# All blocks of the second attention in two rounded parts, on orders of their own

### Which function is being tuned?

```python
x = x + 0.5 * ffn(layernorm(x))      # router: softmax over 32 experts, top 8, renormalised;
x = x + attn(layernorm(x))           #   per expert silu(x Wg) * (x Wu), then Wd (I = 96, H = 256)
x = x + 0.5 * ffn(layernorm(x))
# attn: q of 16 heads, k and v of 4 (HD = 16), rope, causal softmax
scores = jnp.einsum('bhqd,bhkd->bhqk', q, k) * scale
attn = jax.nn.softmax(jnp.where(causal, scores, jnp.finfo(scores.dtype).min), axis=-1)
y = jnp.einsum('bhqk,bhkd->bhqd', attn, v)       # x is (4, 512, 256), fp32
```

### Which lines change?

`IN_ONE` goes: all 16 blocks of the second attention take two exponentials, a remainder on VectorE and two fp32r matmuls. All four lists of steps are new, over the whole kernel. In the attention's stretch the eight new `lo` steps enter `DVE_ORDER`, and some FFN steps stand elsewhere (`("up", 2)` now behind the first `st`, `("begin up", 4)` ahead of the last `back`). The starting matmuls `warm` are spread out more.

```diff
-IN_ONE = [(2, 0, 0), (2, 0, 2), (2, 1, 0), (2, 1, 2), (2, 2, 0), (2, 2, 2), (2, 3, 0), (2, 3, 2)]
...
-                    pe.wait_ge(*is_prob(at))
+                    pe.wait_ge(prob_done, q + 1)
...
-                    p_hi, p, p_lo = prob_of(at)
-                    if at in IN_ONE:
-                        nc.tensor.matmul(dst, v.bitcast(F32), p, start=new, stop=done).then_inc(av_done, 1)
-                    else:
-                        nc.tensor.matmul(dst, v, p_hi, start=new, stop=False)
-                        nc.tensor.matmul(dst, v, p_lo, start=False, stop=done).then_inc(av_done, 1)
+                    p_hi, _, p_lo = prob_of(at)
+                    nc.tensor.matmul(dst, v, p_hi, start=new, stop=False)
+                    nc.tensor.matmul(dst, v, p_lo, start=False, stop=done).then_inc(av_done, 1)
...
-                    if at in IN_ONE:
-                        nc.scalar.activation(p, src[:], ACT.Exp, scale=SCALE, bias=bias).then_inc(free, 1)
-                    else:
-                        nc.scalar.activation(p_hi, src[:], ACT.Exp, scale=SCALE, bias=bias)
-                        nc.scalar.activation(p, src[:], ACT.Exp, scale=SCALE, bias=bias).then_inc(free, 1)
+                    nc.scalar.activation(p_hi, src[:], ACT.Exp, scale=SCALE, bias=bias)
+                    nc.scalar.activation(p, src[:], ACT.Exp, scale=SCALE, bias=bias).then_inc(free, 1)
```

PE_ORDER, a cut of the second attention:

```diff
-    ("s", 2, 8), ("qt", 2, 0, 1), ("s", 2, 9), ("s", 2, 10), ("st", 2, 0, 0), ("down", 0), ("st", 2, 0, 1), ("st", 2, 0, 2), ("s", 2, 11),
-    ("av", 2, 0, 0), ("hidden", 2), ("st", 2, 0, 3), ("s", 2, 12), ("begin down", 1), ("av", 2, 0, 1), ("s", 2, 13), ("st", 2, 1, 0), ("s", 2, 14),
...
-    ("av", 2, 2, 3), ("st", 2, 3, 1), ("st", 2, 3, 2), ("back", 2, 0), ("av", 2, 3, 0), ("st", 2, 3, 3), ("hidden", 3), ("av", 2, 3, 1), ("down", 1),
-    ("av", 2, 3, 2), ("av", 2, 3, 3), ("begin down", 2), ("back", 2, 1), ("begin up", 4), ("down", 2), ("turn", "y", 2), ("up", 4), ("proj", 2),
+    ("s", 2, 8), ("s", 2, 9), ("gate", 3), ("qt", 2, 0, 1), ("s", 2, 10), ("st", 2, 0, 0), ("s", 2, 11), ("down", 0), ("st", 2, 0, 1),
+    ("st", 2, 0, 2), ("up", 2), ("st", 2, 0, 3), ("av", 2, 0, 0), ("s", 2, 12), ("hidden", 2), ("st", 2, 1, 0), ("av", 2, 0, 1), ("s", 2, 13),
...
+    ("av", 2, 2, 1), ("st", 2, 3, 1), ("av", 2, 2, 2), ("st", 2, 3, 2), ("av", 2, 2, 3), ("down", 1), ("st", 2, 3, 3), ("av", 2, 3, 0), ("gate", 5),
+    ("begin down", 2), ("av", 2, 3, 1), ("av", 2, 3, 2), ("back", 2, 0), ("av", 2, 3, 3), ("begin up", 4), ("back", 2, 1), ("up", 4), ("down", 2),
```

More of the change, by code:

```diff
@@ L82 @@
 PE_ORDER = [
-    ("warm", 0), ("warm", 1), ("warm", 2), ("warm", 3), ("warm", 4), ("warm", 5), ("warm", 6), ("warm", 7), ("warm", 8), ("warm", 9), ("warm", 10),
-    ("warm", 11), ("warm", 12), ("turn", "1", 0), ("warm", 15), ("warm", 16), ("part", 0), ("warm", 13), ("warm", 14), ("turn", "1", 1), ("warm", 17),
[11 rows of a table removed]
-    ("turn", "2", 1), ("U", 23), ("begin gate", 0), ("logit", "2", 1), ("D", 21), ("gate", 0), ("D", 22), ("D", 23), ("begin gate", 1), ("gate", 1),
-    ("begin up", 0), ("turn", "a", 2), ("up", 0), ("turn", "a", 3), ("qkv", 2), ("qkv", 3), ("hidden", 0), ("begin gate", 2), ("begin up", 1),
[8 rows of a table removed]
@@ L106 @@
-    ("av", 2, 3, 2), ("av", 2, 3, 3), ("begin down", 2), ("back", 2, 1), ("begin up", 4), ("down", 2), ("turn", "y", 2), ("up", 4), ("proj", 2),
-    ("begin up", 5), ("up", 5), ("hidden", 4), ("begin down", 3), ("turn", "2", 2), ("down", 3), ("begin gate", 6), ("hidden", 5), ("logit", "2", 2),
-    ("gate", 6), ("begin down", 4), ("begin up", 6), ("down", 4), ("begin gate", 7), ("gate", 7), ("begin down", 5), ("up", 6), ("down", 5),
-    ("begin gate", 8), ("hidden", 6), ("gate", 8), ("begin up", 7), ("up", 7), ("begin gate", 9), ("gate", 9), ("hidden", 7), ("begin up", 8),
@@ L110 @@
-    ("up", 8), ("begin down", 6), ("down", 6), ("begin up", 9), ("begin gate", 10), ("hidden", 8), ("gate", 10), ("begin down", 7), ("up", 9),
-    ("down", 7), ("begin down", 8), ("begin up", 10), ("begin gate", 11), ("hidden", 9), ("up", 10), ("gate", 11), ("down", 8), ("hidden", 10),
-    ("begin up", 11), ("up", 11), ("begin down", 9), ("down", 9), ("hidden", 11), ("begin down", 10), ("down", 10), ("begin down", 11), ("down", 11),
+    ("warm", 0), ("warm", 1), ("turn", "1", 0), ("warm", 2), ("warm", 3), ("part", 0), ("warm", 4), ("warm", 5), ("warm", 6), ("turn", "1", 1),
@@ new lines @@
+    ("warm", 7), ("warm", 8), ("part", 1), ("warm", 9), ("logits", 0), ("warm", 10), ("warm", 11), ("warm", 12), ("G", 0), ("warm", 13), ("warm", 14),
[12 rows of a table added]
+    ("begin gate", 1), ("up", 0), ("gate", 1), ("turn", "a", 2), ("turn", "a", 3), ("qkv", 2), ("hidden", 0), ("begin up", 1), ("up", 1),
[8 rows of a table added]
+    ("begin down", 2), ("av", 2, 3, 1), ("av", 2, 3, 2), ("back", 2, 0), ("av", 2, 3, 3), ("begin up", 4), ("back", 2, 1), ("up", 4), ("down", 2),
+    ("turn", "y", 2), ("proj", 2), ("begin down", 3), ("begin up", 5), ("hidden", 4), ("up", 5), ("turn", "2", 2), ("down", 3), ("begin gate", 6),
@@ new lines @@
+    ("gate", 6), ("logit", "2", 2), ("begin down", 4), ("begin up", 6), ("hidden", 5), ("begin gate", 7), ("gate", 7), ("down", 4), ("up", 6),
+    ("begin down", 5), ("begin gate", 8), ("gate", 8), ("hidden", 6), ("begin up", 7), ("up", 7), ("down", 5), ("begin gate", 9), ("gate", 9),
+    ("hidden", 7), ("begin up", 8), ("up", 8), ("begin down", 6), ("down", 6), ("begin down", 7), ("begin up", 9), ("begin gate", 10), ("hidden", 8),
+    ("gate", 10), ("down", 7), ("up", 9), ("begin gate", 11), ("begin up", 10), ("hidden", 9), ("up", 10), ("gate", 11), ("begin down", 8),
@@ L113 @@
+    ("begin up", 11), ("down", 8), ("up", 11), ("hidden", 10), ("begin down", 9), ("down", 9), ("hidden", 11), ("begin down", 10), ("down", 10),
+    ("begin down", 11), ("down", 11),
 ]
 ACT_ORDER = [
-    ("first hi", 2), ("whole", "1", 0), ("turn", "1", 0), ("whole", "1", 1), ("split hi", 1), ("split hi", 2), ("tops", 0), ("turn", "1", 1),
-    ("split hi", 3), ("split hi", 4), ("silu", 0), ("split hi", 5), ("spread", 0), ("split hi", 6), ("split hi", 7), ("hi it", 0), ("silu", 1),
-    ("split hi", 8), ("first hi", 0), ("split hi", 9), ("silu", 2), ("split hi", 10), ("first hi", 1), ("silu", 3), ("split hi", 11), ("hi it", 1),
@@ L119 @@
-    ("table", "silu"), ("split hi", 12), ("split hi", 13), ("hi it", 2), ("silu", 4), ("split hi", 14), ("split hi", 15), ("silu", 5),
[4 rows of a table removed]
-    ("tanh", 14), ("turn", "a", 1), ("qkv", 0), ("ksplit", 0), ("qkv", 1), ("hi it", 13), ("kt", 0), ("split hi", 25), ("qsplit", 1, 0),
[5 rows of a table removed]
-    ("hidden", 0), ("ksplit", 2), ("qkv", 3), ("qsplit", 2, 0), ("qsplit", 2, 1), ("kt", 2), ("ksplit", 3), ("gate", 2), ("qt", 2, 0, 0), ("kt", 3),
[3 rows of a table removed]
-    ("turn", "y", 2), ("turn", "2", 2), ("hidden", 4), ("whole", "2", 2), ("top", "2", 2), ("hidden", 5), ("gate", 6), ("gate", 7), ("hidden", 6),
@@ L135 @@
-    ("gate", 8), ("gate", 9), ("hidden", 7), ("hidden", 8), ("gate", 10), ("hidden", 9), ("gate", 11), ("hidden", 10), ("hidden", 11),
+    ("whole", "1", 0), ("whole", "1", 1), ("turn", "1", 0), ("turn", "1", 1), ("split hi", 1), ("first hi", 2), ("split hi", 2), ("split hi", 3),
+    ("tops", 0), ("silu", 0), ("split hi", 4), ("table", "silu"), ("first hi", 0), ("split hi", 5), ("split hi", 6), ("silu", 1), ("spread", 0),
[5 rows of a table added]
+    ("tops", 1), ("tanh", 12), ("spread", 1), ("tanh", 13), ("turn", "a", 0), ("hi it", 12), ("turn", "a", 1), ("table", "exp"), ("qkv", 0),
[5 rows of a table added]
@@ new lines @@
+    ("gate", 0), ("top", "2", 1), ("gate", 1), ("turn", "a", 2), ("turn", "a", 3), ("qkv", 2), ("ksplit", 2), ("qsplit", 2, 0), ("qkv", 3), ("kt", 2),
+    ("qsplit", 2, 1), ("ksplit", 3), ("gate", 2), ("qt", 2, 0, 0), ("hidden", 0), ("kt", 3), ("qt", 2, 1, 0), ("hidden", 1), ("qt", 2, 0, 1),
+    ("e", 2, 0, 0), ("e", 2, 0, 1), ("e", 2, 0, 2), ("gate", 3), ("e", 2, 0, 3), ("e", 2, 1, 0), ("hidden", 2), ("e", 2, 1, 1), ("e", 2, 1, 2),
+    ("gate", 4), ("qt", 2, 1, 1), ("e", 2, 1, 3), ("e", 2, 2, 0), ("e", 2, 2, 1), ("gather", 2, 0), ("e", 2, 2, 2), ("e", 2, 2, 3), ("e", 2, 3, 0),
@@ L136 @@
+    ("e", 2, 3, 1), ("e", 2, 3, 2), ("e", 2, 3, 3), ("gate", 5), ("gather", 2, 1), ("hidden", 3), ("turn", "y", 2), ("turn", "2", 2), ("hidden", 4),
+    ("whole", "2", 2), ("gate", 6), ("top", "2", 2), ("hidden", 5), ("gate", 7), ("gate", 8), ("hidden", 6), ("hidden", 7), ("gate", 9),
+    ("hidden", 8), ("gate", 10), ("hidden", 9), ("gate", 11), ("hidden", 10), ("hidden", 11),
 ]
 DVE_ORDER = [
-    ("stats", "1", 0), ("norm", "1", 0), ("stats", "1", 1), ("turn", "1", 0), ("norm", "1", 1), ("tops", 0), ("split lo", 2), ("turn", "1", 1),
[16 rows of a table removed]
@@ L156 @@
-    ("stats", "a", 3), ("norm", "a", 2), ("norm", "a", 3), ("turn", "a", 2), ("up", 0), ("gated", 1), ("turn", "a", 3), ("qkv", 2), ("ksplit", 2),
```

(18 more changed lines are left out.)

### What did one profiled run look like?

The page is one execution under the profiler, slowest core; times in us unless marked ns, Lnnn a source line. Parts: engine busy times, 40 slices in busy tenths (PEclk is TensorE's granted clock), DMA queues, the critical chain, the costliest instruction groups (busy, mean ns, idle before and its releaser), DMA issues.

```text
span 225.2 us, 4009 instructions; the slowest of 8 cores (223.9 to 225.2 us)
## 1 busy us (share of the span) xinstructions
PE 215.1 (95%) x1470; PEld 186.0 (83%) x1470; DVE 146.6 (65%) x362; ACT 107.1 (48%) x216; POOL 75.9 (34%) x66
## 2 busy tenths in 40 slices
PE   7898899999999999999999997999999989999995
PEld 2587899999999999999899995667656677878884
DVE  1389895656568788684687577798845455553451
ACT  2398579633451593473932422642777712322220
POOL 8239798985004332222222304220012020242220
PEclk9999999999999999999999999999999999999999
DMA  6999996000000000000001000000000000000000
GB/s 146 285 327 319 326 338 200 1 3 0 0 3 0 0 4 0 3 0 0 3 0 48 0 4 1 0 3 0 0 0 0 3 1 0 3 0 0 23 3 25
DMA packets 5492, 11.67 MB, mean 52 GB/s; under 512 B 736, under 2 KB 2144, under 8 KB 5472
## 3 DMA queue, kind: packets, MB, share of 16 engines
q1 hardware_dynamic: 5040, 11.14, 15.8%
q10 hardware_dynamic: 432, 0.26, 0.6%
HBM read 11.14 MB, written 0.26 MB: 51 GB/s over the span
## 4 chain that ended last, share of the span: by engine, by line
PE 82%; DVE 9%; DMA 3%; issue 2%; DVEq 2%; ACT 1%; SPq 1%; POOL 0%
PE acc L560 5%; PE acc L561 5%; PE acc L562 5%; PE g_ps L470 5%; PE g_ps L471 4%; PE g_ps L472 4%; PE bank L451 4%; PE acc L684 3%; DMA w_in<-in_w 3%; PE bank L660 3%; PE acc L495 2%; PE acc L496 2%; PE g_ps L458 2%; PE acc L497 2%; PE bank L653 2%
## 5 line engine op out<-in xcount | busy, mean ns | idle before, releaser
L1085 POOL TENSOR_TENSOR hid<-hid,R 128x512 f32<-128x512 f32 x12 | 15.5, 1288 | 65.6 <-DVE hid L882 51.3
L1066 POOL TENSOR_TENSOR w_lo<-w_in,w_hi 128x768 fp32r<-128x768 f32 x17 | 31.9, 1894 | 8.9 <-ACT w_hi L702 8.7
L1077 POOL TENSOR_TENSOR hid<-hid,spread 128x512 f32<-128x512 f32 x12 | 15.5, 1291 | 39.3 <-DVE hid L857 39.3
L470 PE MATMUL g_ps<-xt_hi,w_hi 128*128 128x256 f32 x92 | 26.2, 285 | 1.7 <-DVE w_lo L840 0.8
L560 PE MATMUL acc<-w_hi,h_hi 128*128 128x256 f32 x96 | 27.4, 285 | 0.0
L561 PE MATMUL acc<-w_lo,h_hi 128*128 128x256 f32 x96 | 27.1, 282 | 0.0
L562 PE MATMUL acc<-w_hi,h_lo 128*128 128x256 f32 x96 | 27.0, 282 | 0.0
L702 ACT ACTIVATE h_hi<-t_ps 128x512 fp32r<-128x512 f32 x22 | 13.1, 596 | 27.7 <-PE t_ps L451 15.6
L471 PE MATMUL g_ps<-xt_lo,w_hi 128*128 128x256 f32 x92 | 25.7, 279 | 0.0
L472 PE MATMUL g_ps<-xt_hi,w_lo 128*128 128x256 f32 x92 | 25.7, 279 | 0.0
L840 DVE TENSOR_TENSOR h_lo<-t_ps,h_hi 128x512 fp32r<-128x512 f32 x22 | 15.1, 688 | 13.1 <-ACT h_hi L702 13.0
(11 more groups left out here) (185 smaller groups left out, 620.0 us busy)
## 6 DMA issues: line engine op xcount, KB each, us to landing
w_in<-in_w SPq DMA_DIRECT2D x23, 384.0 KB, 12.4
X<-in_x SPq DMA_DIRECT2D x3, 128.0 KB, 8.2
w_in<-in_w SPq DMA_DIRECT2D x3, 128.0 KB, 4.5
qkv_in<-in_qkv SPq DMA_DIRECT2D x1, 384.0 KB, 15.5
proj_in<-in_proj SPq DMA_DIRECT2D x1, 256.0 KB, 15.4
mask<-in_mask SPq DMA_DIRECT2D x1, 256.0 KB, 2.6
out_y<-X SPq DMA_DIRECT2D x2, 128.0 KB, 1.7
X<-in_x ACTq DMA_DIRECT2D x1, 128.0 KB, 3.3
```

The costliest lines, as they stand in the source:

```text
L470: nc.tensor.matmul(dst, hi, xt_hi[:, c, cols], start=(c == 0), stop=False)
L1066: tt(w_lo[:, p, :], w_in[:, p, :], w_hi[:, p, :].bitcast(F32), ALU.subtract).then_inc(split_rest, 1)
L1077: tt(h, h, spread[1].unsqueeze(1).broadcast_to([P, PER, FT]), ALU.mult).then_inc(weighted, 1)
```

### How long did it take before?

| | |
|---|---|
| time, median of 3 | 227.46 us (227.31 to 229.21) |
| profiled execution | 227.01 us, span 225.2 us |
| PE busy | 215.1 us (95%) |
| DVE busy | 146.6 us (65%) |
| ACT busy | 107.1 us (48%) |
| POOL busy | 75.9 us (34%) |
| the chain that ended last | PE 82%, DVE 9%, DMA 3% |
| PE waits for, longest first | `qs` fill 1.4 us, `rows` of L913 1.2 us, `front_xt` 1.0 us |

### What happened to the run time?

Change in run time: +1.9%.

| | before | after |
|---|---|---|
| time, median | 227.38 us (227.11 to 229.21) | 231.82 us (231.02 to 232.12) |
| profiled execution, span | 225.2 us | 229.7 us |

The changed kernel is slower: ratio 1.0191, 95% interval 1.0168 to 1.0215. The time went up by 4.4 us, where 2.0 us less than the 227.46 us of the first measurement was forecast.

A forecast was written before the change was run, and what follows sets the result against it. The prediction took TensorE to bound the stage where the change acts, the second attention. It summed 227.5 - 3.2 (matmul time saved) + 1.2 (waits coming back) = 225.5 us, with a range from 223.8 to 227.9.

The forecast's parts named there:

- TensorE's gain of 3.2 us: Second attention, second tile's attention times V: eight fp32 blocks of 0.86 us become pairs of 0.46, taking 3.2 us off TensorE's path.
- some 1.2 us come back as waits of TensorE: Second attention: with VectorE close to full and three block buffers held longer, an estimated 1.2 us of the gain returns.
- In the other stages I see no work removed: Stages outside the second attention: the new orders remove no work there, so the sum has no term for them.
- The strongest way to a slower kernel: Second attention: all eight blocks make TensorE wait for subtractions, 5.9 us against 3.2 saved, about 230.1 us; slower by over 1%: 0.08.

### Why was the prediction wrong?

The main cause of the slower kernel is the new lists of steps, the fixed order in which each engine does its work, and not the blocks in two parts. With the lists alone, and the eight fp32 blocks kept, the kernel took 234.11 us, 1.0306 times the kernel before (1.0284 to 1.0329). With lists and split it took 231.82 us (1.0191), and with the split alone on the old lists 1.0031 times as long as before.

- **TensorE's gain of 3.2 us, eight blocks at 0.46 in place of 0.86 us: right.** Every block became a pair of 0.23 us matmuls, and TensorE's busy time fell from 215.1 to 212.2 us. The Trainium skill, "FP8 and Floating Point Precision", section "TensorE Precision Notes", says that true fp32 goes through the array four times; the trace agrees roughly, with 0.86 us for an fp32 block against 0.23 us for one rounded pass, 3.7 times.
- **Of which some 1.2 us come back as waits of TensorE: near for the lists that were measured with it.** On the new lists the split shortened the second attention from 35.0 to 32.4 us, a gain of 2.6 us, so 0.6 us came back. On the old lists, with the remainders put in just ahead of the next one, more than all came back: the second attention took 33.9 us in place of 32.7, with three waits for a remainder, 2.4 us together, and the kernel was 0.7 us slower. What the split is worth depends on where its remainders stand in VectorE's list.
- **"In the other stages I see no work removed", and so no term in the sum for them: this is the step that failed.** No work was removed, and none added, but the work was put in another order, and the sum took that as free. It cost 3.06%, 7.0 us, by itself, with the eight fp32 blocks kept; 2.3 us of it arise inside the second attention, the rest ahead of it. With the split the whole came to 4.4 us slower.
- **The strongest way to a slower kernel, eight waits for a remainder and 230.1 us: the wrong way.** In the changed kernel TensorE's waits by line hold none for a remainder of a probability. The time stood lost before the first block: 4.4 us at the first matmul of split weights, 5.1 at the first scores.

Where the lists lose: with the old start of some 20 us put back into the changed kernel it took 229.17 and 229.36 us, so the start is worth about 2.5 us. With the old lists up to the end of the first FFN it took 1.0050 times as long as before, so 3.2 of the 4.4 us lie ahead of the second attention. The last 1.1 us have two parts. At the entry of the second attention keys and queries reach TensorE later (8.8 us from the third product for queries, keys and values to the first scores, before 7.8), and the blocks give a little of that back. And behind this entry the clock fell on 11 of the 56 cores of that run's executions: their median span is 226.5 us, that of the others 225.2, that of the kernel before 224.6. So about half of the 1.1 us is the clock, an estimate. That the later keys and queries are the cause at the entry is read from the trace; no run took them away alone.

In the start two things stand one behind the other. The first is eight warming matmuls, 3.2 us of TensorE's chain, between the first transpose and the router's logits. Spread out, they don't bring TensorE to its faster rate in time. The kernel before runs thirteen in a row, and from 6.1 us on (median of eight cores) one takes 0.22 us; the changed kernel runs two, waits some 4 us for the first tile, and one takes 0.43 us until 10.5 us. Its chain from 7.35 to 12.40 us, nearly all at the slower rate, would be 2.5 us shorter at the other, an estimate. The second is VectorE's remainder of the second tile, which stands behind a split of weights of 2.33 us and the router's weights.

Neither half alone brings the time back: with TensorE's old start alone the kernel took 231.92 us, with the other engines' old start alone 231.85 us. The two failed in different ways. In the first, TensorE was done early, waited for VectorE's remainder (4.2 us on the slowest core), and on seven of eight cores the granted clock fell; the core that kept its clock had a span of 226.9 us, the others 228.1 to 229.9. In the second the remainder came 1.6 us earlier, but TensorE was still in its warming matmuls and transposes, with 0.43 us for a warming matmul until 12.4 us.

The diff showed both: the `warm` steps were moved in between, and `("turn", "1", 1)` behind `("route", 0)`. The prediction read the list of steps only where the computation changed.

### What carries over to other kernels?

A new order of steps over a whole kernel is a change of its own, and often the larger one: price its start, and each entry of a stage, from the steps that come later than they did, before counting what the named change saves. To measure it, run the change on the old order and the old computation on the new order; here the two halves gave +0.7 and +7.0 us, and together +4.4, so they don't add up. A restored half of an order can show nothing where the other half, a new stall at its seam or a lower clock takes the gain away: look at the cores that did not meet it. And warming matmuls are no filling to be spread at will: here thirteen in a row brought TensorE to its faster rate by 6.1 us, two and a wait of some 4 us, with the others strewn among the work, only by 10.5 us.

### What did the runs show of the hardware?

A wait of TensorE early in the kernel was paid for twice. With TensorE's old start alone the logits came 2.9 us earlier, but an idle stretch of 4.2 us followed, and the granted clock was then 0.55 from 15 to 20 us and 0.77 from 20 to 25. The chain shows the same matmul (256 columns) in this stretch of that run, and in the changed kernel at a granted clock of 1.00:

```profile
20.68 0.21 PE g_ps L462
```

```profile
40.58 0.12 PE g_ps L463
```

In the kernel before with the new start, idle time of 2.6 us between 30 and 35 us was followed by a clock of 0.50 from 35 to 40. A fall didn't follow every time: in the first of these runs one core, idle for 3.4 us at that point, kept 1.00, and in the second one core, idle for 3.0 of the five us. The Trainium skill, "TensorE: Matmul & The Clock Gate", section "What's actually happening", names the two levels, 1.2 and 2.4 GHz, and lets an idle array fall to the lower one; both runs agree, but for these two cores.

The rise at the start has to be read from the matmuls. The profile's clock reads 1.00 from 0 to 15 us in the kernel before and in the changed one, yet the same warming matmul (512 columns) takes 0.43 us at first and 0.22 us later, the ratio of the two levels. In the kernel before, the first of 0.22 us came at 6.1 us (median of eight cores), behind a row of thirteen that began at 1.35 us; in the changed kernel, with two of them, a wait of 4.3 us (on its slowest core) and the rest among transposes and other matmuls, at 10.5 us.

VectorE's split of a weight piece (128x768, both operands in SBUF) took 2.33 us in the changed kernel, while GpSimd did splits of its own from 14.31 to 17.54 us:

```profile
14.31 1.81 POOL L1053 TENSOR_TENSOR w_lo<-w_in,w_hi 128x768 fp32r<-128x768 f32 x1 [7.36 <-ACT w_hi L692]
16.09 1.45 POOL L1046 TENSOR_TENSOR w_lo<-w_in,w_hi 128x256 fp32r<-128x256 f32 x1
```

In the kernel before the same step took 0.95 us, with GpSimd idle until 13.42 us:

```profile
12.60 0.95 DVE L840 TENSOR_TENSOR w_lo<-w_in,w_hi 128x768 fp32r<-128x768 f32 x1
```

The Trainium skill, "SBUF — State Buffer", section "Who interferes with whom", says that a tensor_tensor of VectorE with both inputs in SBUF contends with GpSimd's reads; the trace agrees, by 1.4 us on the chain of the start. That this overlap, by itself, makes part of the loss was not tried.
